# Residual addition and first sum into y moved from GpSimd to VectorE in the epilogue of layer 1, two units reordered

## The chip, the cores and the metric

One Trainium2 chip (trn2), one of its cores. The metric is the device time of one execution in microseconds (us), lower is better; time before: 1396.9 us, the median of three executions.

## What is computed

Two transformer layers on x of shape (8, 256, 256), float32. The reference, cut to what the kernel's stages show:

```python
# layer 1: attention without mask, 16 heads of 128, RMS norm on q and k
qn = rms_norm(einsum('bse,ehd->bshd', ln(x), wq), q_scale)     # k the same, v without norm
a  = einsum('bhqk,bhkd->bqhd', softmax(einsum('bqhd,bkhd->bhqk', qn, kn)), v)
x  = x + ln(einsum('bqhd,hde->bqe', a, wo))                    # x1 = x + z
# layer 2: a transformer block on h0 = ln(x1), normalised and added
h0 = ln(x1)
h  = h0 + attention(ln(h0; ln1_w, ln1_b)) + bo                 # rope, causal, biases
m  = moe(ln(h; ln2_w, ln2_b))                                  # 4 experts, 2 of them weighted
x  = x1 + ln(h + m)
```

`ln` is (v - mean) / sqrt(var + 1e-5) over the last axis. What this case is about is the step between the layers, once for each of the 8 sequences: z = ln(y), x1 = x + z, h0 = ln(x1), the start of layer 2's sum y = h0 + bo, and xn = ln(h0), which is transposed and becomes the input of layer 2.

## The kernel before

The attention of a layer is cut into 32 **units**: a unit U is one group of four heads for one of the 8 sequences; groups are the outer loop, sequences the inner one. Units 0 to 31 are layer 1, 32 to 63 layer 2, and the mixture of experts follows. In unit U an engine does the attention of U and, between its steps, the projections q, k, v of unit V = U + 1, so that TensorE has independent work. Each engine has its own hand-written list of helper calls for a kind of unit, the same for all units of the kind and run in exactly that order; semaphores join the lists. Nothing is reordered at run time: a waiting call holds up all that stands behind it on its engine.

The kinds around the change are `unit_1_epilogue` (units 25 to 30, a loop), `unit_1_last` (unit 31, which projects for the first unit of layer 2) and `unit_2_first` (unit 32). In these eight units the last head group of layer 1 has been summed for sequences 0 to 7, one a unit, and the step between the layers is done for it. On VectorE (DVE) it is three rounds of `epilogue_1_stats(b, k)`, `epilogue_1_mean(b, k)` and `epilogue_1_out(b, k)` for k = 0, 1, 2: statistics, variance, normalised output (z, h0, xn, all in the tile `xn`). GpSimd (POOL) does `ln_power`, the power -1/2 between mean and out (L432), `residual_x1` (L440, res = res + xn, on semaphores z_done and res_in) ahead of round 1, and `start_y` (L447, y = xn + bo, on h0_done) ahead of round 2's output, which overwrites `xn` and waits for it by y_set (L1259). Besides, POOL does the RMS powers (L455, L457) and splits each new weight tile into a high and a low part (`split_high` L425, `split_low` L428).

One attention unit runs as follows, heads h = 0 to 3, pairs of heads by j: TensorE (PE) `transpose_qk(U, j)` (L1917, layer 1 only) into the bank ps_tr; ScalarE (ACT) `copy_qkT` (L653, the high part) and DVE `low_qkT(U, j)` (L1124, the low part); PE `scores(U, h)` (L1949 in layer 1, L1945 in layer 2), where heads 0 and 1 wait for low_qkT 0 and 1, heads 2 and 3 for low_qkT 2 and 3, and head h from 2 on also for `exp_head(U, h - 2)`, which frees the bank; DVE `row_max` (L1175, L1181); ACT `exp_head` (L712); DVE `normalise` (L1192); PE `transpose_probs` (L1963); ACT `copy_probsT` (L677, L679); PE `probs_v` (L1976); ACT `o_high`, DVE `o_low` (L1198, L1204); PE `out_project` (L2005); DVE `add_y` (L1214). `transpose_x` (L2019) turns `xn`, `xT_out` (L766, L770) copies it.

In layer 2 the projections of q and k come out transposed (`project_T`, L1867; v by L1900), ACT adds their bias (`add_bias(V, i)`, L664), and rope follows: the SP queue swaps the two halves of the partitions by two DMAs (`swap_halves`, L295), and DVE does `rotate_a` (L1154, needs the bias), `rotate_b` (L1162, needs the swap) and `rotate_sum` (L1169). PE's scores of layer 2 wait for the sums. SP's order in a unit is: load the v input (L287), the next weight tile (L273), swaps 0 and 1, store x1 (L360, then wait until it has landed), swaps 2 and 3, load the next q input (L282), load the next residual input (L356).

In unit 31 the projections of V = 32 are of this second form, and unit 32 is the first attention of layer 2.

```python
def rotate_b(V, i):
    dve.wait_ge(swap_in[i], 32 * (V - UL) + 32)
def swap_halves(V, i):
    sp.wait_ge(qk_biased, 4 * (V - UL) + i + 1)
def scores(U, h, layer, bank_free=None):
    if layer == 0 and h % 2 == 0:
        pe.wait_ge(qkT_low_done, 4 * U + h + 2)
```

(`layer` 0 is layer 1 of the text, UL is 32.)

## Time and profile before

| | us |
|---|---|
| median of three executions (1396.48 to 1398.28) | 1396.9 |
| the profiled execution | 1397.0 |
| its span in the trace | 1395.0 |
| TensorE busy | 1370.6 (98%) |
| VectorE busy | 1152.5 (83%) |
| ScalarE busy | 951.2 (68%) |
| GpSimd busy | 416.2 (30%) |
| mean granted clock of TensorE | 0.998 |

The span is the time between the first and the last instruction of the trace; the execution's own time is 2.0 us longer. The busy share of TensorE is that of overlapping instructions: a matmul's record runs on while the next has begun, so a short gap ahead of a refilled pipeline does not show as idle, and the time of a unit is best read from start to start. A row of the timeline has its start, its duration, the engine, and in brackets for how long the engine had been idle and what it waited for. Units 25 to 32 lie between 554 and 733 us.

### The profile page before, as it was taken

What the parts mean: (1) busy time and instruction counts of PE and PEld (TensorE: products, weight loads), DVE (VectorE), ACT (ScalarE), POOL (GpSimd) and SP (SyncE); (2) the same over time, 40 slices, a digit from 0 to 9 for tenths busy, and PEclk for the clock granted to TensorE, in tenths of its full rate; (3) what the DMA queues carried; (4) which work ended last, traced back from release to release, by engine and by line L of the source; (5) the groups of instructions that cost most, each with busy time, mean ns of one, the idle gap of its engine ahead of it and who ended that gap; (6) DMA issues with size and microseconds to landing.
All of it is one profiled execution on the core that took longest, in us unless ns stands there. A gap on an engine that the chain in (4) does not pass through costs nothing.

```text
span 1395.0 us, 33558 instructions
## 1 busy us (share of the span) xinstructions
PE 1370.6 (98%) x9299; PEld 1241.7 (89%) x9299; DVE 1152.5 (83%) x3151; ACT 951.2 (68%) x3348; POOL 416.2 (30%) x510
## 2 busy tenths in 40 slices
PE   8999999999999999999999999999999999999997
PEld 7888888888888888888889999999999999998896
DVE  7787787787777777878898888888888888888888
ACT  7677776776776776777766666666666665666884
POOL 4344333333333333565531111111111111111754
PEclk9999999999999999999999999999999999999999
DMA  4211111112112112222244444444444444442112
GB/s 151 91 61 67 54 68 67 53 64 71 53 60 75 53 60 83 76 83 83 83 129 136 135 126 129 130 135 133 131 135 135 131 130 132 115 114 73 31 38 69
DMA packets 77594, 130.59 MB, mean 94 GB/s; under 512 B 10961, under 2 KB 17393, under 8 KB 77553
## 3 DMA queue, kind: packets, MB, share of 16 engines
q1 hardware_dynamic: 77408, 130.00, 30.6%
q8 instruction: 22, 0.36, 0.1%
q14 instruction: 20, 0.16, 0.0%
q10 hardware_dynamic: 144, 0.07, 0.0%
HBM read 26.22 MB, written 4.19 MB: 22 GB/s over the span
## 4 chain that ended last, share of the span: by engine, by line
PE 91%; DVE 4%; ACT 2%; issue 2%; DMA 1%; SPq 0%; ACTq 0%; DVEq 0%; POOL 0%
PE ps_proj L1900 24%; PE ps_proj L1867 13%; PE ps_y L2005 12%; PE ps_tr L1963 7%; PE ps_s L1949 6%; PE ps_s L1945 6%; PE ps_o L1992 5%; PE ps_o L1976 5%; PE ps_tr L1917 4%; PE ps_o L1978 3%; PE ps_proj L2047 2%; PE ps_tr L2073 1%; DVE qkT_low L1124 1%; PE ps_s L2019 1%; PE ps_o L2073 1%
## 5 line engine op out<-in xcount | busy, mean ns | idle before, releaser
L1192 DVE TENSOR_SCALAR probs<-probs,inv_sum 128x256 f32<-128x256 f32 (+1 forms) x512 | 172.1, 378 | 9.1
L712 ACT ACTIVATE probs<-probs,neg_max 128x128 f32<-128x128 f32 (+1 forms) x256 | 114.1, 453 | 93.5 <-DVE neg_max L1181 93.4
L425 POOL CAST w_high<-w_stage (+1 forms) x64 | 40.0, 626 | 427.8 <-DMA w_stage<-in_weights 427.8
L1867 PE MATMUL ps_proj<-xq_high,w_high 128*128 128x256 f32 x512 | 156.9, 307 | 0.0
L2005 PE MATMUL ps_y<-w_high,oT_high 128*128 128x256 f32 (+1 forms) x512 | 149.5, 292 | 1.3 <-DVE oT_low L1204 0.6
L703 ACT ACTIVATE scratch<-ps_proj 128x128 f32<-128x128 f32 x504 | 132.7, 285 | 26.4 <-PE ps_proj L1900 26.4
L1867 PE MATMUL ps_proj<-xq_low,w_high 128*128 128x256 f32 x512 | 144.8, 283 | 0.0
L1867 PE MATMUL ps_proj<-xq_high,w_low 128*128 128x256 f32 x512 | 144.6, 282 | 0.0
L2005 PE MATMUL ps_y<-w_low,oT_high 128*128 128x256 f32 (+1 forms) x512 | 143.7, 281 | 0.0
L2005 PE MATMUL ps_y<-w_high,oT_low 128*128 128x256 f32 (+1 forms) x512 | 143.7, 281 | 0.0
L457 POOL TENSOR_TENSOR rstd_qk<-meansq,minus_half 128x4 f32<-128x4 f32 x128 | 134.8, 1053 | 10.0
L1963 PE MATMUL ps_tr<-ident_sb,probs 128*128 128x128 f32 x896 | 133.2, 273 | 0.1
L455 POOL TENSOR_TENSOR meansq<-sumsq,eps_sum 128x4 f32<-128x4 f32 x128 | 26.5, 207 | 333.3 <-ACT scratch L703 333.3
L712 ACT ACTIVATE probs<-ps_s,neg_max 128x256 f32<-128x256 f32 x256 | 119.2, 482 | 8.7 <-DVE neg_max L1175 8.1
L1963 PEld LDWEIGHTS ps_tr<-ident_sb,probs 128*128 128x128 f32 x896 | 106.9, 140 | 15.1 <-DVE probs L1192 0.9
L653 ACT ACTIVATE qkT_high<-ps_tr,qk_root_sb 128x512 fp32r<-128x512 f32 x128 | 85.2, 692 | 42.0 <-PE ps_tr L1917 41.9
L703 ACT ACTIVATION_READ_ACCUMULATOR scratch<-ps_proj 128x1 f32 x504 | 109.2, 217 | 0.0
L1175 DVE TENSOR_REDUCE neg_max<-ps_s 128x2 f32<-128x512 f32 x128 | 88.0, 687 | 24.8 <-PE ps_s L1949 24.8
L1900 PE MATMUL ps_proj<-w_high,xv_high 128*128 128x512 f32 (+1 forms) x252 | 107.7, 428 | 0.0
L1900 PE MATMUL ps_proj<-w_high,xq_high 128*128 (+1 forms) x248 | 105.5, 426 | 0.0
L2005 PEld LDWEIGHTS ps_y<-w_high,oT_high 128*128 128x128 f32 x512 | 96.5, 189 | 6.4 <-DVE oT_low L1204 3.5
L1124 DVE SCALAR_TENSOR_TENSOR qkT_low<-ps_tr,qk_root_sb,qkT_high 128x512 fp32r<-128x512 f32 x128 | 90.6, 744 | 12.0 <-ACT qkT_high L653 10.5
(235 smaller groups left out, 4551.5 us busy)
## 6 DMA issues: line engine op xcount, KB each, us to landing
w_stage<-in_weights SPq DMA_DIRECT2D x64, 256.0 KB, 2.6
scratch<-rot_a SPq DMA_DIRECT2D x128, 128.0 KB, 2.3
base_sum<-rot_b SPq DMA_DIRECT2D x128, 128.0 KB, 2.3
xq_high<-xT_high SPq DMA_DIRECT2D x63, 256.0 KB, 2.3
xq_low<-xT_low SPq DMA_DIRECT2D x63, 256.0 KB, 2.4
xv_high<-xT_high SPq DMA_DIRECT2D x63, 256.0 KB, 2.3
xv_low<-xT_low SPq DMA_DIRECT2D x63, 256.0 KB, 2.4
res<-in_x SPq DMA_DIRECT2D x14, 256.0 KB, 2.8
```

What stands on the lines that cost most here:

```text
L457: pool.tensor_tensor(rstd_qk[:, i], meansq[:, i], minus_half[:, 0:GH], ALU.pow).then_inc(rstd_qk_done, 1)
L653: act.activation(qkT_of(0, which, pair), ps_tr[j % 2][:], ACT.Copy, scale=qk_root_sb[:, which:which + 1]).then_inc(qkT_high_done, 1)
L703: last = act.activation(scratch[:, i % 2, h * D:(h + 1) * D], src[:, h * D:(h + 1) * D], ACT.Square, accum_out=sumsq[:, i, h:h + 1])
L712: last = act.activation(probs[:, h, t, 0:n], src, ACT.Exp, scale=1.0 if layer == 0 else -1.0, bias=neg_max[:, h, t:t + 1], accum_out=row_s ...
L1124: dve.scalar_tensor_tensor(qkT_of(1, which, pair), ps_tr[j % 2][:], qk_root_sb[:, which:which + 1], qkT_of(0, which, pair).bitcast(F32), A ...
L1175: last = dve.tensor_reduce(neg_max[:, h], ps_s[h % 2][:].rearrange("p (t k) -> p t k", t=NT), axis=X, op=ALU.max, negate=True)
L1192: last = dve.tensor_scalar(probs[:, h, t, 0:n], probs[:, h, t, 0:n], inv_sum[:, h, t:t + 1], None, ALU.mult)
L1867: last = pe.matmul(ps_proj[i % 2][:, hh * T:(hh + 1) * T], w_part[w][:, lo:lo + D], xq_part[a][:, c], start=(hh == 0 and n == 0), stop=(n ...
L1900: last = pe.matmul(dst[:], src[a][:, c, t * P:(t + 1) * P], w_cols(base, 2 * m + c, 0, GW, w), start=(n == 0), stop=(n == 5))
L1945: last = pe.matmul(ps_s[h % 2][:, t * T:t * T + n], qkT_full[:, 0, h, t * P:(t + 1) * P], qkT_full[:, 1, h, 0:n], start=(t == 0), stop=Tru ...
L1963: last = pe.transpose(ps_tr[h % 2][:, k * T + q * P:k * T + (q + 1) * P], probs[:, h, q, k * P:(k + 1) * P], ident_sb[:])
L2005: last = pe.matmul(ps_y[:, t * E:(t + 1) * E], oT_part[a][:, h, t * P:(t + 1) * P], w_cols(base, 6 + h // 2, (h % 2) * E, E, w), start=(h ...
```

## The change

`residual_x1` and `start_y` leave GpSimd's program and become VectorE's, with the same operands and semaphores. In `unit_1_epilogue` (units 25 to 30) nothing else moves: residual_x1 stands right behind `epilogue_1_out(b, 0)` and start_y right behind `epilogue_1_out(b, 1)`. In `unit_1_last` and `unit_2_first` (units 31 and 32) the lists of GpSimd, ScalarE, VectorE and TensorE are also written in another order. SP's list is the same. Not in the diff below: in unit 32 TensorE's `transpose_x` moves from ahead of the last three output projections to ahead of the last two, its second and third output projection and the weighted sums change places with projections and transposes, ScalarE takes `add_bias(V, 0)` right behind the first exponentials, and GpSimd takes `ln_power` of round 0 ahead of split_high and that of round 1 ahead of split_low.

```diff
@@ -437,19 +437,6 @@
-            def residual_x1(b):
...
-            def start_y(b):
...
@@ -493,11 +480,9 @@
                 ln_power(ln + 0)
                 rms_power(V, 0)
                 split_high(U)
-                residual_x1(b)
                 rms_power(V, 1)
                 ln_power(ln + 1)
                 rms_power(V, 2)
-                start_y(b)
                 ln_power(ln + 2)
                 rms_power(V, 3)
                 split_low(U)
...
@@ -507,23 +492,19 @@
 
                 V = U + 1
                 ln_power(ln + 0)
-                residual_x1(b)
                 split_high(U)
                 split_low(U)
                 ln_power(ln + 1)
-                start_y(b)
                 ln_power(ln + 2)
                 xT_low(n, b)
 
             def unit_2_first(U, n, b, ln):
...
@@ -931,42 +912,42 @@
                 V = U + 1
                 copy_qkT(U, 0)
                 copy_qkT(U, 1)
+                add_bias(V, 0, 0)
                 copy_qkT(U, 2)
                 copy_qkT(U, 3)
-                add_bias(V, 0, 0)
                 exp_head(U, 0, 0)
                 exp_head(U, 1, 0)
                 exp_head(U, 2, 0)
+                add_bias(V, 1, 0)
                 copy_probsT(U, 0, 0)
-                add_bias(V, 1, 0)
                 copy_probsT(U, 1, 0)
+                exp_head(U, 3, 0)
+                copy_probsT(U, 2, 0)
+                o_high(U, 0, 0)
                 add_bias(V, 2, 0)
-                exp_head(U, 3, 0)
-                o_high(U, 0, 0)
+                copy_probsT(U, 3, 0)
                 add_bias(V, 3, 0)
-                copy_probsT(U, 2, 0)
-                copy_probsT(U, 3, 0)
                 o_high(U, 1, 0)
+                xT_out(n, b, 0)
                 copy_v(U, 0, V)
                 copy_v(U, 1, V)
-                xT_out(n, b, 0)
...
+
+            def residual_x1(b):
+
+                dve.wait_ge(z_done, b + 1)
+                dve.wait_ge(res_in, 16 * (NB + b) + 16)
+                dve.tensor_tensor(res[:].rearrange("p t e -> p (t e)"), res[:].rearrange("p t e -> p (t e)"),
+                                   xn[:].rearrange("p t e -> p (t e)"), ALU.add).then_inc(x1_ready, 1)
+
+            def start_y(b):
+
+                dve.wait_ge(h0_done, b + 1)
+                dve.tensor_tensor(y[:, bass.ds(b, 1)].rearrange("p b t e -> p (b t) e"), xn[:],
+                                   bo_sb[:].unsqueeze(1).to_broadcast([P, NT, E]), ALU.add).then_inc(y_set, 1)
...
                 epilogue_1_out(b, 0)
+                residual_x1(b)
                 row_max(U, 0, 0)
...
                 epilogue_1_out(b, 1)
+                start_y(b)
                 epilogue_1_stats(b, 2)
...
@@ -1619,76 +1615,80 @@
             def unit_1_last(U, b):
 
                 V = U + 1
+                low_qkT(U, 0)
+                low_qkT(U, 1)
                 epilogue_1_stats(b, 0)
                 epilogue_1_mean(b, 0)
-                low_qkT(U, 0)
-                epilogue_1_out(b, 0)
-                low_qkT(U, 1)
+                row_max(U, 0, 0)
                 low_qkT(U, 2)
-                epilogue_1_stats(b, 1)
-                row_max(U, 0, 0)
+                rotate_b(V, 0)
                 row_max(U, 1, 0)
                 low_qkT(U, 3)
                 normalise(U, 0, 0)
+                epilogue_1_out(b, 0)
+                rotate_a(V, 0)
+                residual_x1(b)
+                row_max(U, 2, 0)
+                normalise(U, 1, 0)
+                epilogue_1_stats(b, 1)
+                normalise(U, 2, 0)
+                row_max(U, 3, 0)
                 epilogue_1_mean(b, 1)
-                row_max(U, 2, 0)
-                rotate_a(V, 0)
-                normalise(U, 1, 0)
-                rotate_b(V, 0)
-                normalise(U, 2, 0)
+                rotate_sum(V, 0)
+                rotate_a(V, 1)
+                normalise(U, 3, 0)
                 epilogue_1_out(b, 1)
-                row_max(U, 3, 0)
+                o_low(U, 0, 0)
                 epilogue_1_stats(b, 2)
-                rotate_sum(V, 0)
-                normalise(U, 3, 0)
+                start_y(b)
+                rotate_b(V, 1)
                 epilogue_1_mean(b, 2)
-                o_low(U, 0, 0)
-                rotate_b(V, 1)
-                rotate_a(V, 1)
+                rotate_sum(V, 1)
                 rotate_a(V, 2)
+                rotate_b(V, 2)
+                o_low(U, 1, 0)
+                rotate_a(V, 3)
                 epilogue_1_out(b, 2)
-                rotate_b(V, 2)
+                rotate_sum(V, 2)
                 rotate_b(V, 3)
-                rotate_a(V, 3)
-                o_low(U, 1, 0)
-                rotate_sum(V, 1)
-                rotate_sum(V, 2)
+                add_y(U)
                 rotate_sum(V, 3)
-                add_y(U)
 
             def unit_2_first(U, b):
 
                 V = U + 1
                 heads = first_head(dve, U)
+                epilogue_1_stats(b, 0)
                 row_max(U, 0, 1)
-                epilogue_1_stats(b, 0)
+                epilogue_1_mean(b, 0)
                 row_max(U, 1, 1)
-                epilogue_1_mean(b, 0)
                 normalise(U, 0, 1)
+                epilogue_1_out(b, 0)
                 row_max(U, 2, 1)
                 normalise(U, 1, 1)
-                epilogue_1_out(b, 0)
+                residual_x1(b)
                 rotate_a(V, 0)
+                epilogue_1_stats(b, 1)
+                normalise(U, 2, 1)
+                epilogue_1_mean(b, 1)
+                rotate_a(V, 1)
+                rotate_b(V, 0)
                 row_max(U, 3, 1)
-                normalise(U, 2, 1)
-                rotate_a(V, 1)
-                epilogue_1_stats(b, 1)
-                normalise(U, 3, 1)
-                epilogue_1_mean(b, 1)
-                rotate_b(V, 0)
-                rotate_b(V, 1)
                 o_low(U, 0, 1, heads)
                 epilogue_1_out(b, 1)
                 rotate_sum(V, 0)
                 epilogue_1_stats(b, 2)
+                normalise(U, 3, 1)
+                rotate_b(V, 1)
                 epilogue_1_mean(b, 2)
+                start_y(b)
                 rotate_sum(V, 1)
                 rotate_b(V, 2)
-                rotate_b(V, 3)
                 epilogue_1_out(b, 2)
-                o_low(U, 1, 1, heads)
                 rotate_a(V, 2)
                 rotate_a(V, 3)
+                o_low(U, 1, 1, heads)
+                rotate_b(V, 3)
                 rotate_sum(V, 2)
                 add_y(U)
                 rotate_sum(V, 3)
...
@@ -2191,30 +2191,30 @@
                 transpose_qk(U, 0)
                 transpose_qk(U, 1)
                 project(V, 0, 1, w_v)
+                scores(U, 0, 0, (xT_copied, xT_count))
                 transpose_qk(U, 2)
                 transpose_qk(U, 3)
-                scores(U, 0, 0, (xT_copied, xT_count))
                 scores(U, 1, 0)
+                scores(U, 2, 0)
+                scores(U, 3, 0)
+                transpose_probs(U, 0, 0)
                 project(V, 1, 1, w_v)
-                scores(U, 2, 0)
-                transpose_probs(U, 0, 0)
-                project(V, 2, 1, w_v)
-                scores(U, 3, 0)
                 transpose_probs(U, 1, 0)
                 probs_v(U, 0, 0)
+                transpose_probs(U, 2, 0)
+                probs_v(U, 1, 0)
+                project(V, 2, 1, w_v)
                 project(V, 3, 1, w_v)
-                probs_v(U, 1, 0)
-                transpose_probs(U, 2, 0)
-                project(V, 4, 1, w_v)
                 transpose_probs(U, 3, 0)
                 probs_v(U, 2, 0)
                 probs_v(U, 3, 0)
-                project(V, 5, 1, w_v)
                 out_project(U, 0, w_u)
-                transpose_x(n, U)
+                project(V, 4, 1, w_v)
                 out_project(U, 1, w_u)
                 out_project(U, 2, w_u)
                 out_project(U, 3, w_u)
+                transpose_x(n, U)
+                project(V, 5, 1, w_v)
...
```


Three places of the orders that come out of it follow. The first is VectorE in a unit of the loop, units 25 to 30, from the output of z on. Before:

```order
L1106 TENSOR_SCALAR xn<-y,mean_var,rstd 128x256 [waits ln_rstd,xT_done]
L1106 TENSOR_SCALAR xn<-y,mean_var,rstd 128x256
L1175 TENSOR_REDUCE neg_max<-ps_s 128x2 [waits s_done]
L1123 REGISTER_ALU
L1124 SCALAR_TENSOR_TENSOR qkT_low<-ps_tr,qk_root_sb,qkT_high 128x512 [waits qkT_high_done]
L1123 REGISTER_ALU
L1124 SCALAR_TENSOR_TENSOR qkT_low<-ps_tr,qk_root_sb,qkT_high 128x512 [waits qkT_high_done]
```


Now (res<-res,xn is residual_x1; the lines of the file have moved by some 20):

```order
L1087 TENSOR_SCALAR xn<-y,mean_var,rstd 128x256 [waits ln_rstd,xT_done]
L1087 TENSOR_SCALAR xn<-y,mean_var,rstd 128x256
L1217 REGISTER_ALU
L1218 ISA [waits z_done]
L1219 TENSOR_TENSOR res<-res,xn 128x512 [waits res_in]
L1156 TENSOR_REDUCE neg_max<-ps_s 128x2 [waits s_done]
L1104 REGISTER_ALU
L1105 SCALAR_TENSOR_TENSOR qkT_low<-ps_tr,qk_root_sb,qkT_high 128x512 [waits qkT_high_done]
```


The addition of the residual stands between the output of z and the first row maximum, ahead of the second pair of low parts.

The second place is VectorE at the start of unit 31, from low_qkT(U, 0) on (qkT_low is low_qkT, neg_max row_max, scratch<-scratch,rope_sb rotate_b). Before, up to low_qkT(U, 3):

```order
L1124 SCALAR_TENSOR_TENSOR qkT_low<-ps_tr,qk_root_sb,qkT_high 128x512 [waits qkT_high_done]
L1106 TENSOR_SCALAR xn<-y,mean_var,rstd 128x256 [waits ln_rstd,xT_done]
L1106 TENSOR_SCALAR xn<-y,mean_var,rstd 128x256
L1124 SCALAR_TENSOR_TENSOR qkT_low<-ps_tr,qk_root_sb,qkT_high 128x512 [waits qkT_high_done] x2
L1240 MEMSET pause 128x1 [waits x1_ready]
L1089 BN_STATS stats<-res 128x6 x2
L1175 TENSOR_REDUCE neg_max<-ps_s 128x2 [waits s_done] x2
L1124 SCALAR_TENSOR_TENSOR qkT_low<-ps_tr,qk_root_sb,qkT_high 128x512 [waits qkT_high_done]
```


Now, up to the same call:

```order
L1105 SCALAR_TENSOR_TENSOR qkT_low<-ps_tr,qk_root_sb,qkT_high 128x512 [waits qkT_high_done,tables_copied]
L1105 SCALAR_TENSOR_TENSOR qkT_low<-ps_tr,qk_root_sb,qkT_high 128x512 [waits qkT_high_done]
L1070 BN_STATS stats<-y 128x6 [waits y_added]
L1070 BN_STATS stats<-y 128x6
L1075 MEMSET pause 128x1 [waits ln_stats]
L1077 BN_AGGR mean_var<-stats 128x2 x2
L1082 TENSOR_SCALAR var_eps<-mean_var 128x2 [waits ln_aggr]
L1156 TENSOR_REDUCE neg_max<-ps_s 128x2 [waits s_done]
L1105 SCALAR_TENSOR_TENSOR qkT_low<-ps_tr,qk_root_sb,qkT_high 128x512 [waits qkT_high_done]
L1143 TENSOR_TENSOR scratch<-scratch,rope_sb 128x512 [waits swap_in0]
L1156 TENSOR_REDUCE neg_max<-ps_s 128x2 [waits s_done]
L1105 SCALAR_TENSOR_TENSOR qkT_low<-ps_tr,qk_root_sb,qkT_high 128x512 [waits qkT_high_done]
```


Low_qkT(U, 3) has come behind rotate_b(V, 0), which waits for the swap by DMA, and behind both row maxima; before, rotate_b(V, 0) stood behind it and two normalisations.

The third is TensorE in the same stretch, one row for each run of matmuls with one destination (ps_tr<-qk is transpose_qk, ps_s scores, ps_proj the projections). Before:

```order
L1867 MATMUL ps_proj0<-xq_high,w_high 128x256
...
L1917 MATMUL ps_tr0<-ident_sb,qk 128x128 x4
L1917 MATMUL ps_tr1<-ident_sb,qk 128x128 x4
L1949 MATMUL ps_s0<-qkT_high 128x256
...
L1949 MATMUL ps_s1<-qkT_high 128x256
...
L1867 MATMUL ps_proj1<-xq_high,w_high 128x256
...
L1949 MATMUL ps_s0<-qkT_high 128x256
...
L1963 MATMUL ps_tr0<-ident_sb,probs 128x128 x4
```


Now:

```order
L1867 MATMUL ps_proj0<-xq_high,w_high 128x256
...
L1949 MATMUL ps_s0<-qkT_high 128x256
...
L1917 MATMUL ps_tr0<-ident_sb,qk 128x128 x4
L1917 MATMUL ps_tr1<-ident_sb,qk 128x128 x4
L1949 MATMUL ps_s1<-qkT_high 128x256
...
L1949 MATMUL ps_s0<-qkT_high 128x256
...
L1949 MATMUL ps_s1<-qkT_high 128x256
...
L1963 MATMUL ps_tr0<-ident_sb,probs 128x128 x4
L1867 MATMUL ps_proj1<-xq_high,w_high 128x256
```


Scores 0 has moved ahead of the second pair of transposes, and scores 2 and 3 now follow scores 1 at once, where the second projection stood.

## Rows read from the trace of the kernel before

**Rows 1.** The page, part 1: busy time of TensorE, its share of the span, instructions

```profile
PE 1370.6 (98%) x9299; PEld 1241.7 (89%) x9299; DVE 1152.5 (83%) x3151; ACT 951.2 (68%) x3348; POOL 416.2 (30%) x510
```

**Rows 2.** Windows of units 27, 31, 32, 33: length, busy time by engine, clock

```profile
598.84:621.02 22.18, 21.93 (x139) 19.06 (x137) 17.88 (x53) 16.53 (x63) 12.88 (x17) 1.00 0.25 83
687.38:710.41 23.03, 22.40 (x161) 20.54 (x160) 21.30 (x59) 16.15 (x40) 7.74 (x9) 1.00 0.47 139
710.41:732.92 22.51, 19.30 (x134) 17.39 (x133) 20.11 (x74) 13.00 (x41) 9.53 (x9) 1.00 0.37 106
732.92:750.83 17.91, 17.91 (x131) 16.86 (x130) 16.33 (x50) 11.36 (x39) 3.55 (x3) 1.00 0.55 161
```

**Rows 3.** Waits of TensorE from 554 to 735 us: total us, times, longest

```profile
PE ps_s L2019 <- DVE xn L1106: 1.8, 1, 1.8
PE ps_tr L1917 <- DVE qkT_low L1124: 1.6, 2, 1.0
```

**Rows 4.** Timeline of unit 27, first half: start, duration, engine [idle before <-releaser]

```profile
601.41 0.73 DVE L1106 TENSOR_SCALAR xn<-y,mean_var,rstd 128x256 f32 x2
602.72 0.69 DVE L1175 TENSOR_REDUCE neg_max<-ps_s 128x2 f32<-128x512 f32 x1 [0.58 <-PE ps_s L1949]
603.33 1.40 DVE L1124 SCALAR_TENSOR_TENSOR qkT_low<-ps_tr,qk_root_sb,qkT_high 128x512 fp32r<-128x512 f32 x2
605.05 0.28 PE L1949 MATMUL ps_s<-qkT_high 128*128 128x256 f32 x1
```

**Rows 5.** Timeline of unit 27, second half

```profile
616.28 0.74 DVE L1106 TENSOR_SCALAR xn<-xn,mean_var,rstd 128x256 f32<-128x256 f32 x2 [0.90 <-POOL rstd L432]
617.06 0.69 DVE L1198 TENSOR_TENSOR oT_low<-ps_o,oT_high 128x512 fp32r<-128x512 f32 x1
617.97 0.36 PE L2005 MATMUL ps_y<-w_high,oT_high 128*128 128x256 f32 x1
```

**Rows 6.** Timeline of unit 31, TensorE

```profile
690.90 0.65 PE L1917 MATMUL ps_tr<-ident_sb,qk 128*128 128x128 f32 x4 [0.61 <-DVE qkT_low L1124]
692.82 0.28 PE L1867 MATMUL ps_proj<-xq_high,w_high 128*128 128x256 f32 x1
```

**Rows 7.** Timeline of unit 31, ScalarE

```profile
688.07 1.26 ACT L653 ACTIVATE qkT_high<-ps_tr,qk_root_sb 128x512 fp32r<-128x512 f32 x2
692.18 0.83 ACT L664 ACTIVATE rot_a<-ps_proj,bias_q_sb 128x256 f32<-128x256 f32 x2
```

**Rows 8.** The page, parts 5 and 6: a group of exponentials, and the first half swap

```profile
L712 ACT ACTIVATE probs<-ps_s,neg_max 128x256 f32<-128x256 f32 x256 | 119.2, 482 | 8.7 <-DVE neg_max L1175 8.1
...
scratch<-rot_a SPq DMA_DIRECT2D x128, 128.0 KB, 2.3
```

**Rows 9.** The instructions of L1169: ns least, median, most

```profile
L1169 DVE TENSOR_TENSOR qk<-qk,scratch x64: 678/684/742, 700.6 to 1278.6; 128x512 f32<-128x512 f32 x64
```

**Rows 10.** Timelines of units 31 and 32, GpSimd

```profile
693.00 1.30 POOL L428 TENSOR_TENSOR w_low<-w_stage,w_high 128x512 fp32r<-128x512 f32 x1
...
713.43 1.29 POOL L428 TENSOR_TENSOR w_low<-w_stage,w_high 128x512 fp32r<-128x512 f32 x1
```

**Rows 11.** Timeline of unit 32, VectorE

```profile
713.62 1.45 DVE L1192 TENSOR_SCALAR probs<-probs,inv_sum 128x128 f32<-128x128 f32 x2
...
715.74 0.55 DVE L1192 TENSOR_SCALAR probs<-probs,inv_sum 128x128 f32<-128x128 f32 x2
```

**Rows 12.** Timeline of unit 32, its last third

```profile
728.91 0.69 DVE L1162 TENSOR_TENSOR base_sum<-base_sum,rope_sb 128x512 f32<-128x512 f32 x1 [2.03 <-DMA base_sum<-rot_b]
730.30 0.66 PE L2019 MATMUL ps_s<-ident_sb,xn 128*128 128x128 f32 x4 [1.85 <-DVE xn L1106]
```

**Rows 13.** Timeline of TensorE, the last matmul of the program

```profile
1386.94 0.28 PE L2073 MATMUL ps_tr<-w_high,w_low 128*128 128x256 f32 x1
```

**Rows 14.** Windows at the end of the program, clock ahead of the DMA columns

```profile
1388.50:1389.00 0.50, 0.00 (x0) 0.00 (x0) 0.47 (x2) 0.00 (x0) 0.50 (x1) 1.00 0.00 0
1389.00:1389.50 0.50, 0.00 (x0) 0.00 (x0) 0.43 (x3) 0.00 (x0) 0.50 (x2) 0.60 0.00 0
```

39 lines of the change are left out of this document (15 added, 24 removed).

## The prediction

> **What bounds the kernel now.** I read the page's busy shares first: TensorE is at 98%, no other engine above 83% [rows 1], so time is lost only where TensorE waits. The windows cut at the starts of the units give each unit's length and show the clock at full level (1.00) in all of them [rows 2]. A loop unit of the epilogue takes 22.18 us, unit 31 takes 23.03, unit 32 takes 22.51, and unit 33, the same work as unit 32 but for one transpose of xn, takes 17.91 with TensorE busy in all of it. Four transposes cost 0.44, so unit 32 holds about 22.51 - 17.91 - 0.44 = 4.2 us of waiting; in unit 31 I count 1.4 us (its matmuls at their pace add up to 21.6). All that this change can win lies in those 5.6 us. The waits of TensorE between 554 and 735 us name two big ones: 1.8 us for xn in unit 32 and 1.6 us in two pieces for low_qkT [rows 3]. GpSimd is never named: its two additions lie beside other work, and taking them away wins nothing by itself.
>
> **Units 25 to 30: two additions more on VectorE, nothing else moved.** An addition of 128x512 on VectorE takes 0.68 us, the next instruction starting about 0.60 after it [rows 9]. residual_x1 comes between the output of z, which ends at 601.41 + 0.73 = 602.14, and the first row maximum, which starts at 602.72 after 0.58 us of waiting for TensorE's scores [rows 4]. That idle time hides nearly all of it: 602.14 + 0.15 for the wait on its own result + 0.60 = 602.89, so the row maximum is 0.17 late. Behind it the queue has no gap: the second pair of low parts ends at 603.33 + 1.40 = 604.73, now 604.90. TensorE's scores 2, which need them, start at 605.05 [rows 4]; a matmul starts 0.2 to 0.25 behind a low part (617.06 + 0.69 = 617.75 to 617.97 in rows 5), so some 0.1 of the 0.17 comes through, and a little for refilling the pipeline. start_y adds 0.6 ahead of the statistics of h0, but behind them scale_qk waits for GpSimd anyway, and the output of xn starts only after 0.90 us of waiting for GpSimd's power [rows 5]; start_y on GpSimd was part of what it waited for. What is left is 0.1 to 0.2 in front of that output and of o_low, which TensorE takes without slack. Per unit I take 0.17 (0 if the small slacks hold, 0.4 if each delay comes through), for six units **+1.0** (0 to 2.4).
>
> **Unit 31: a new wait of TensorE.** The order now puts scores 0 to 3 nearly side by side and the second projection behind them. Scores 2 need low_qkT(3), and on VectorE this stands behind rotate_b(V, 0) and row_max(1). I follow it from the end of unit 30, which stays in place. ScalarE's first two copies take 688.07 to 689.33 [rows 7]. Low parts 0 and 1 follow, to 690.2 (two take 1.40 in rows 4). Scores 0 start at 690.45, the second pair of transposes at 691.2, scores 1 at 692.0, and TensorE is through at 692.8. That is the moment at which it had done the same work before, having lost 0.61 us to its earlier wait [rows 6], and went straight on with the second projection at 692.82 [rows 6]. Now it comes to scores 2 there. ScalarE: add_bias(V, 0) at 689.9 to 690.7 (0.83 in rows 7); the copies for low parts 2 and 3 then end at 692.5 and 693.1. VectorE: low part 2 ends at 693.3. rotate_b(V, 0) needs the swap: two DMAs, the second issued at about 691.3, and 2.3 from issue to landing [rows 8], so 693.6 or somewhat later beside the weight load. It then meets GpSimd: split_low runs from 693.00 to 694.30 [rows 10] and nothing in the new order moves it. At 713.62 two normalising instructions of VectorE, 0.55 together elsewhere in that unit, took 1.45 us, to 715.07, beside such a split from 713.43 to 714.72 [rows 10, 11]: VectorE stood still until GpSimd's instruction ended. I take the same here, so row_max(1) starts at 694.95, low part 3 runs from 695.6 to 696.3 and scores 2 start at 696.5: **3.7 us** of idle TensorE where there was none. Without any wait for swap or GpSimd the serial order alone (rotate_b, row_max, low part from 693.2 on at 0.6, 0.6 and 0.75) gives 695.2 and 2.5 us; with a swap 1.7 us slower than the median it is 4.7.
>
> The Trainium skill, page "SBUF — State Buffer", section "Who interferes with whom", says that a VectorE instruction with two SBUF inputs and a GpSimd instruction that reads SBUF exclude each other, the one that comes second waiting to the end. The trace agrees with waiting to the end, for a single-input instruction (1.45 instead of 0.55); for one with two inputs, as rotate_b is, no row shown here decides. Without that block the wait would be 3.1 us, and the sum below 0.6 lower.
>
> After it the unit runs on ScalarE and VectorE: row_max(2) at 698.8 behind two normalising steps, z, a rotation and residual_x1, exponentials 2 (twice 482 ns and what lies between, 0.9 in all [rows 8]) to 700.4, add_bias(V, 1) to 701.25, and only then the copy that probs_v(0) needs, to 701.85. TensorE, through with the second projection and two transposes at 700.7, waits 1.2 us more, and 0.5 ahead of the second transposes. From there on its own work carries it to 715.5, against 710.41 before: **+5.1** for the unit. Bounds: +1.9 (a stall of 2.5, and the 0.6 us that were lost later in the unit won back) and +6.7 (4.7, and 2.0 for the later waits).
>
> **Unit 32: a gain.** Its last big wait is rotate_b(V, 3), 2.03 us for its swap, with the output of xn behind it and TensorE behind that for 1.85 us [rows 12]. In the new order the rotation stands behind xn and o_low(1), and nothing urgent behind it, so this wait goes, and so does the blocked normalisation of rows 11, since split_low moves behind the second power. Late next is o_low(1): the two output projections that need it now close the unit, and VectorE reaches it behind ten calls from o_low(0) on. Walking all four lists with the durations above I get 1.2 us of waiting there, 0.5 at the first output projection, 0.7 at the third weighted sum, 0.5 at the first two transposes, in all a unit of 21.2 us: **-1.3**. If the short waits vanish it is -3.2 (1.0 of the 4.2 left), if o_low(1) comes as late as the wait it replaces, +0.5.
>
> **The clock.** TensorE's last matmul of the program starts at 1386.94 [rows 13]; the clock is at full level until 1389.00 and falls to the lower one (1.2 GHz) in the next half microsecond, mean 0.60 [rows 14], so 2.2 us after the last work. TensorE's wait of 1.85 us in unit 32 [rows 12] lowered nothing (1.00 in rows 2). A stall of 3.7 us is longer than either, so the clock may fall in it. For how long it then stays down no row shows. If as long after the restart as it took to fall, half of 2 us is lost: **+1.0**, between 0 and 2.9 (half of the 5.8 us for which it is down at the end).
>
> **Sum.** 1.0 + 5.1 - 1.3 + 1.0 = +5.8 us. The profiled execution took 1397.0, the median of the runs is 1396.9: 1396.9 + 5.8 = **1402.7 us**. By the ends of the terms the likeliest case runs from about 1399.5 to 1407.5, as they won't all fall to one side. A measurement of this kernel can tell about 0.2%, 2.8 us, from no change.
>
> **Rivals.**
> 1. *The stall is at its floor and is paid for (no change).* Scores 2 wait 2.5 us, the later 0.6 us are won back, unit 32 wins 2 to 3, the loop costs 0.3, the clock stays. 1396.9 + 1.9 - 2.2 + 0.3 = 1396.9, to 1399.5. For it: the landing of a swap has 2.3 us as its median, and unit 32 has 4.2 us to give. Against it: VectorE's list is serial, and GpSimd's split lies where it lies. Chance 0.19.
> 2. *Faster.* TensorE hardly waits in unit 31 because low part 3 comes in time; this asks for it before 692.6, where I find 696.3, and it would need copies 2 and 3 of ScalarE more than a microsecond earlier and the rotation out of the way. Unit 31 then wins 0.8 of its 1.4, unit 32 3.2: 1396.9 - 4.0 = 1392.9; it decides from a stall of about 0.5 us. Against it stand the order of the calls and the copies, which cannot start before the transposes. Chance 0.08.
> 3. *GpSimd blocks the moved additions in the loop.* start_y stands beside GpSimd's RMS power of about 1.0 us. If an addition that finds GpSimd at work waited for its end, o_low and the output of xn would come 0.9 later in each of six units: +5.4 more, 1408. Against it: of 64 two-input additions of one kind the longest took 0.74 against 0.68 [rows 9]. Chance 0.09. The page of the Trainium skill named above is this rival's rule, as both instructions read SBUF.
>
> **How the numbers follow.** Likeliest, slower by the stall: 0.64; with rival 3 slower by over 0.2% is 0.73. Rival 1 is within 0.2% (0.19), rival 2 faster (0.08). The range takes in the likeliest case and most of rival 1: 1397.3 to 1407.7; it leaves out rival 2 and rival 3's upper part.
>
> **What would show it.** Right: units 25 to 30 at 22.2 to 22.5 us from start to start; in unit 31 a wait of TensorE at its third scores of 2.5 to 4.7 us for qkT_low, with rotate_b ahead of it waiting for DMA or stretched beyond 0.7; unit 31 at 26 to 29 us; no wait of 1.8 us for xn in unit 32, which takes 19.5 to 22. A clock under 1.00 behind the stall shows the fourth term. Wrong: unit 31 under 24.5 us, a loop unit above 22.7, or loss in units where no list changed.

## The result, and the profile after

The changed kernel takes **1406.4 us** (median of five runs, 1403.2 to 1407.3) against 1398.0 for the kernel before (five runs, 1396.5 to 1398.8; the 1396.9 that the prediction starts from is the median of three of them): ratio **1.0054**, 95% interval 1.0042 to 1.0065. The prediction was 1402.7 (1397.3 to 1407.7), slower by over 0.2% with a chance of 0.73. The sign held, and the time lies inside the range, near its upper end; of the 8.4 us lost the sum had 5.8. The execution in the profile took 1406.7 us, with a span of 1404.7 and a mean granted clock of 0.996. One of the twelve executions of the run called e10 below took 3296.5 us, and is left out of its median and ratio.

First the windows of units 27, 31, 32 and 33 of the changed kernel, in the columns of [rows 2]: busy time of TensorE, its weight loads, VectorE, ScalarE, GpSimd, then the granted clock and DMA.

```profile
600.11:622.46 22.35, 22.10 (x137) 19.13 (x136) 18.90 (x55) 16.55 (x63) 11.11 (x15) 1.00 0.24 82
689.47:719.84 30.37, 25.10 (x161) 23.21 (x160) 24.99 (x64) 14.68 (x38) 5.29 (x6) 0.89 0.33 96
719.84:740.61 20.77, 19.55 (x133) 17.41 (x133) 19.04 (x73) 14.26 (x44) 6.26 (x7) 1.00 0.44 127
740.61:758.51 17.90, 17.90 (x131) 16.85 (x130) 16.22 (x50) 11.27 (x39) 3.36 (x3) 1.00 0.55 161
```

A loop unit is 0.17 longer than in [rows 2], unit 31 is 7.34 longer (30.37 for 23.03) at a mean clock of 0.89, unit 32 is 1.74 shorter (20.77 for 22.51). In TensorE's waits between 554 and 745 us (total, times, longest) the 1.8 us for xn of [rows 3] is gone, and low part 3 stands on top:

```profile
PE ps_s L1949 <- DVE qkT_low L1105: 5.4, 8, 3.8
PE ps_tr L1917 <- DVE qkT_low L1105: 1.0, 1, 1.0
PE ps_o L1976 <- ACT probsT L658: 1.0, 1, 1.0
PE ps_y L2005 <- DVE oT_low L1185: 0.7, 2, 0.5
PE ps_o L1976 <- ACT probsT L661: 0.3, 1, 0.3
```

The chain of waits shows what that wait consists of (start, duration, what):

```profile
693.36 2.54 DMA scratch<-rot_a
...
695.92 1.54 DVE scratch L1143
...
698.07 0.67 DVE qkT_low L1105
...
698.78 2.93 PE ps_s L1949 x12
```

The swap lands, rotate_b(V, 0) takes 1.54 us, row_max(1) and low part 3 follow, and TensorE's scores 2 start, 9.31 us after its first transposes of the unit (689.47). Beside it the timeline of VectorE and GpSimd in unit 31:

```profile
695.92 1.54 DVE L1143 TENSOR_TENSOR scratch<-scratch,rope_sb 128x512 f32<-128x512 f32 x1 [0.58 <-DMA scratch<-rot_a]
697.39 0.68 DVE L1156 TENSOR_REDUCE neg_max<-ps_s 128x2 f32<-128x512 f32 x1
697.99 0.73 DVE L1105 SCALAR_TENSOR_TENSOR qkT_low<-ps_tr,qk_root_sb,qkT_high 128x512 fp32r<-128x512 f32 x1
...
695.65 1.26 POOL L428 TENSOR_TENSOR w_low<-w_stage,w_high 128x512 fp32r<-128x512 f32 x1
```

rotate_b started 0.27 us after GpSimd's split_low and ran 0.86 longer than its 0.68 elsewhere. The twelve matmuls of scores 2 and 3 took 2.93 us, since the clock had fallen in the wait (from the first start to the twelfth it is 2.52 us here and 1.41 in e5, at full clock). The windows of half a microsecond (length, TensorE busy, granted clock, DMA) show when it fell and when it rose:

```profile
697.00:697.50 0.50, 0.00 (x0) 1.00 0.00 0
697.50:698.00 0.50, 0.00 (x0) 0.81 0.00 0
698.00:698.50 0.50, 0.00 (x0) 0.50 0.00 0
704.00:704.50 0.50, 0.50 (x5) 0.50 0.00 0
704.50:705.00 0.50, 0.50 (x5) 0.86 0.00 0
```

It was at 1.2 GHz from 697.8 to 704.6, 6.8 us, though TensorE worked all the time from 698.78 on.

Counted from sum to sum into y (VectorE's add_y of each unit, against the profile before), the 9.7 us between the two spans are: 1.2 before the first unit is over, 0.95 in units 25 to 30, 5.6 in units 31 and 32, 0.1 in units 33 to 56, 1.9 in units 57 to 60, and nothing behind. The first of these and the 1.9 had no term in the prediction. Against e3, e9 and e10 below, the 1.9 would be 2.2 to 2.4: the profile before happens to be 0.3 to 0.4 longer than theirs in units 57 to 60, with a normalisation of VectorE in unit 60 that took 1.18 us beside GpSimd's split_low.

### The profile page after: what moved, and what is told of

It is laid out like the page before. It is cut to its first block, busy times and chain, and to the rows that moved or that the text cites. A ratio compares the mean times of both kernels' runs of the same rounds, so it can differ in the third digit from the quotient of the medians.

```text
span 1404.7 us, 33546 instructions
## 1 busy us (share of the span) xinstructions
PE 1375.7 (98%) x9299; PEld 1245.0 (89%) x9299; DVE 1163.9 (83%) x3167; ACT 950.9 (68%) x3348; POOL 400.7 (29%) x494
## 4 chain that ended last, share of the span: by engine, by line
PE 89%; DVE 5%; ACT 2%; issue 2%; DMA 1%; POOL 1%; DVEq 0%; ACTq 0%; SPq 0%; POOLq 0%
PE ps_proj L1900 23%; PE ps_proj L1867 13%; PE ps_y L2005 12%; PE ps_tr L1963 7%; PE ps_s L1949 6%; PE ps_s L1945 6%; PE ps_o L1992 5%; PE ps_o L1976 4%; PE ps_tr L1917 4%; PE ps_o L1978 3%; PE ps_proj L2047 2%; PE ps_tr L2073 1%; PE ps_s L2019 1%; PE ps_o L2073 1%; DVE qkT_low L1105 1%
```

## The experiments

Twelve kernels were run, with 5 to 12 executions each, against the kernel before, whose median was 1397.7 to 1398.2. "Units 31 and 32" and the like are differences from the profile before, counted as above. A ratio's interval reaches 0.0009 to 0.0014 to either side (1.3 to 2.0 us), so where two repairs of 1 to 2 us are compared the traces carry the reading, and the ratios only bound it.

| kernel | median us | ratio (95%) | start | 25 to 30 | 31, 32 | 57 to 60 |
|---|---|---|---|---|---|---|
| changed | 1406.4 | 1.0054 (1.0042 to 1.0065) | 1.2 | 0.95 | 5.6 | 1.9 |
| e1 low part 3 first | 1403.0 | 1.0033 (1.0022 to 1.0044) | 0.9 | 0.9 | 3.7 | 1.2 |
| e2 moves only | 1400.9 | 1.0016 (1.0007 to 1.0025) | 1.5 | 0.8 | 0.3 | 1.7 |
| e3 unit 32 only | 1397.7 | 0.9996 (0.9987 to 1.0005) | 1.2 | 0.0 | 0.3 | -0.3 |
| e4 28 dummies | 1405.9 | 1.0053 (1.0039 to 1.0066) | 0.7 | 0.9 | 5.2 | 3.1 |
| e5 15 dummies | 1405.6 | 1.0052 (1.0039 to 1.0066) | 1.7 | 0.95 | 3.4 | 3.0 |
| e6 projection back | 1405.2 | 1.0052 (1.0039 to 1.0066) | 0.9 | 1.0 | 5.1 | 1.1 |
| e7 split_low late | 1404.9 | 1.0054 (1.0040 to 1.0068) | 1.5 | 0.95 | 3.9 | 1.3 |
| e8 padded before | 1400.1 | 1.0018 (1.0009 to 1.0027) | 1.9 | 0.0 | 0.1 | 1.1 |
| e9 padded late | 1398.5 | 0.9999 (0.9990 to 1.0008) | 1.5 | 0.0 | 0.9 | -0.4 |
| e10 before again | 1398.2 | 1.0000 (0.9991 to 1.0009) | 1.1 | 0.1 | 1.8 | -0.4 |
| e11 e1 and e7 together | 1404.3 | 1.0034 (1.0021 to 1.0047) | 1.7 | 0.7 | 4.6 | 1.2 |
| e12 e11 and dummies | 1403.2 | 1.0033 (1.0021 to 1.0045) | 2.0 | 0.9 | 2.4 | 0.8 |

### e1: low part 3 ahead of the rotation

```diff
 low_qkT(U, 2)
+low_qkT(U, 3)
 rotate_b(V, 0)
 row_max(U, 1, 0)
-low_qkT(U, 3)
 normalise(U, 0, 0)
```

> The changed kernel, with one call moved: in unit 31 VectorE does low_qkT(U, 3) right behind low_qkT(U, 2), ahead of rotate_b(V, 0) and row_max(U, 1). Stall theory: the third scores of unit 31 start about 2.3 us earlier against the start of the unit (low part 3 from 4.3 to 5.0 instead of 8.4 to 9.1), TensorE waits 1.5 instead of 3.8 us there, the clock stays at 1.00 and the 2.9 us of half speed go too: 1401 to 1402.5 us. Theory of the additions (VectorE's two more instructions in eight units make the loss, the order of unit 31 none): no change, 1405 to 1407.

The wait of 3.8 us for low part 3 went, but two others took its place in unit 31, ahead of scores 2 and of scores 3, both for the exponentials that free the bank. TensorE's timeline:

```profile
695.99 0.36 PE L1949 MATMUL ps_s<-qkT_high 128*128 128x256 f32 x1 [1.21 <-ACT probs L693]
...
698.44 0.39 PE L1949 MATMUL ps_s<-qkT_high 128*128 128x256 f32 x1 [1.50 <-ACT probs L693]
```

The exponentials of head 1 wait for row_max(1), which still stands behind rotate_b. Scores 2 start 6.72 us after the start of the unit instead of 9.31. Units 31 and 32 are 2.0 us better than in the changed kernel, part of it because the clock was down for 3.4 us instead of 6.8; it did not stay at 1.00, as the theory had it, and the median is 1403.0 and not at most 1402.5. Some 3.7 us of the loss against the kernel before are left. The order of VectorE's calls does cost this much, but low part 3 is only the first thing behind the rotation.

### e2: the moves without the new order

The loop is as changed; the lists of units 31 and 32 are those of before, with the two additions moved (here of unit 31; GpSimd's list loses both):

```diff
 epilogue_1_out(b, 0)
+residual_x1(b)
 low_qkT(U, 1)
...
 epilogue_1_out(b, 1)
+start_y(b)
 row_max(U, 3, 0)
```

> Both additions on VectorE in all eight units, right behind the outputs of rounds 0 and 1, but with all lists of units 31 and 32 otherwise in the old order. Stall theory: six loop units 0.16 us longer each (+1.0), units 31 and 32 within 1 us of before, no wait above 1.9 us, clock at 1.00: ratio to before 1.0007 to 1.0014, 1398 to 1399.5. Theory of the additions: the whole loss stays, ratio 1.004 or more.

The loop units are each 0.16 longer, just as in the changed kernel, and units 31 and 32 together 0.3. So the new order, and not the two additions, makes the 5.6 us there. The ratio of 1.0016 is more than these 1.1 us; units 57 to 60, whose code the edit leaves alone, give 1.7 more (on these see e8).

### e3: unit 32 alone

The kernel before, with all four lists of unit 32 as changed, of which VectorE's begins:

```diff
+epilogue_1_stats(b, 0)
 row_max(U, 0, 1)
-epilogue_1_stats(b, 0)
+epilogue_1_mean(b, 0)
 row_max(U, 1, 1)
-epilogue_1_mean(b, 0)
 normalise(U, 0, 1)
+epilogue_1_out(b, 0)
```

> The kernel before with unit 32 alone as in the changed kernel (its lists on all four engines, its two additions on VectorE). Stall theory: units 25 to 31 as before, unit 32 1.7 us shorter (20.8 instead of 22.5), clock at 1.00: 1395 to 1396.5, ratio 0.9980 to 0.9993. If unit 32's gain was only the wait made up that unit 31 had caused, there is none: ratio 1.000.

The expected gain is not there: units 31 and 32 are 0.3 us longer than before, ratio 0.9996. The rows tell why. When TensorE begins unit 32's scores at 712.00, VectorE is in the middle of unit 31's rotation sums, which GpSimd's xT_low (from 711.31, 1.45 us) holds up, and the first statistics of unit 32 start 1.94 us after TensorE:

```profile
710.94 2.37 DVE L1167 TENSOR_TENSOR qk<-qk,base_sum 128x512 f32<-128x512 f32 x2
...
713.94 0.43 DVE L1087 BATCH_NORM_STATS2 stats<-y 128x6 f32<-128x256 f32 x1
...
717.37 0.55 PE L1976 MATMUL ps_tr<-ident_sb,probs 128*128 128x128 f32 x3 [1.07 <-DVE probs L1190]
```

In the changed kernel TensorE begins unit 32 at 719.84 and VectorE's statistics start at 719.41, ahead of it. Unit 32's gain there goes with VectorE's head start; behind the old unit 31, which leaves VectorE late, the new order of unit 32 wins nothing. Whether the head start comes from unit 31's stall or from its new order is not separated: in all eight kernels with the new unit 31, unit 32 takes 20.8 us, whether unit 31 takes 27.1 (e12) or 30.4.

### e4 and e5: dummy matmuls in the stall

```diff
 scores(U, 1, 0)
+pe.wait_ge(y_added, U)
+keep_busy(28)
 scores(U, 2, 0)
```

and 15 instead of 28 in e5. keep_busy(n) issues n matmuls whose result is overwritten, and the wait is for the bank that they write.

> The changed kernel with 28 dummy matmuls of 128x128 between the second and the third scores of unit 31, into a bank of ps_y that the next output projection overwrites; the result is the same. They fill about 3 us of the stall. Clock theory: the scores wait until the same moment, but the clock stays at 1.00, so unit 31 is 2.9 us shorter, 1403 to 1404 us. If half speed costs nothing because the unit is bound by ScalarE and VectorE there, no change: 1406.

The clock stayed at 1.00, but the 28 dummies took 6.17 us and held scores 2 up until 11.52 us after the start of the unit. From scores 2 to unit 32 it was 18.4 us, against 21.1 in the changed kernel; as the other engines could run ahead meanwhile, this alone didn't settle the price of the clock. The median is 1405.9, not the 1403 to 1404 of the theory.

> Edit: the changed kernel, with 15 dummy matmuls (of the kind that took 0.22 us each in the run with 28) between scores 1 and scores 2 of unit 31; 3.35 us, so that they end ahead of low part 3 and scores 2 start at the same moment, 9.15 us after the start of the unit. They write a bank that is free then. Theory (the lower clock behind the stall costs 2.6 us of unit 31): the granted clock stays at 1.00, the stretch from scores 2 to the start of unit 32 takes 18.6 us instead of 21.2, ratio 1.0035 (1.0028 to 1.0042). Rival (the clock costs about 1 us, and the run with 28 dummies gained the rest because ScalarE and VectorE caught up while scores 2 were held back by 2.2 us): 20.2 us for the stretch, ratio 1.0047. That the clock costs nothing: 1.0054.

Here scores 2 start 9.16 us after the start of the unit, 0.15 earlier than in the changed kernel (the offsets that the expectations give were read from the chain, and are 0.15 lower), and the clock is at 1.00 in the whole unit. The windows of its units 31 and 32:

```profile
690.25:718.33 28.08, 26.05 (x192) 23.97 (x190) 24.78 (x64) 14.69 (x38) 5.33 (x6) 1.00 0.35 104
718.33:739.19 20.86, 19.61 (x134) 17.48 (x134) 19.05 (x73) 14.37 (x44) 6.32 (x7) 1.00 0.43 127
```

From scores 2 to unit 32 it is 18.9 us and not 21.1: the lower clock costs **2.1 us**, twice the 1 us of the rival, somewhat under the theory's 2.6. Unit 31 as a whole takes 28.08 us and not 30.37. The whole kernel's ratio (1.0052, expected 1.0035) hardly shows it: the median is 0.8 us below that of the changed kernel, and the profile has 1.0 us more in units 57 to 60 and 0.5 at the start. The dummies go with another 1 us there, in e4 also; under e8 it is traced to unit 58.

### e6: real work in the stall

```diff
 scores(U, 1, 0)
+project(V, 1, 1, w_v)
 scores(U, 2, 0)
 scores(U, 3, 0)
 transpose_probs(U, 0, 0)
-project(V, 1, 1, w_v)
```

> Edit: the changed kernel, with project(V, 1) put back between scores 1 and scores 2 of unit 31, where it stood before the change. Its 12 matmuls are 1.4 us of real work in the stall of 3.8. Theory (what the stall costs is idle time plus the lower clock behind it): the wait at scores 2 shrinks to some 2.4 us, scores 2 start at the same 9.15 us, the clock falls less or not at all; unit 31 is 1.5 to 3.5 us shorter, ratio 1.0028 to 1.0042. Rival (behind scores 2 the unit runs on ScalarE and VectorE, so work of TensorE moved ahead only makes its later waits longer): the gain is at most 0.5 us, ratio 1.0050 or more, with the waits for probsT 1 to 1.4 us longer than in the changed kernel.

The rival was right. TensorE's waits in unit 31 are now:

```profile
PE ps_s L1949 <- DVE qkT_low L1105: 2.8, 2, 2.3
PE ps_tr L1963 <- DVE probs L1173: 1.8, 1, 1.8
```

The stall shrank from 3.8 to 2.3 us, and a new one of 1.8 stands where the projection had been. The clock stayed up in the first and fell 2.1 us behind the end of the second, at 704.7 (with a third wait, of 0.89 us, between), for 3.4 us. The two units gained 0.5 us. The longer wait is for VectorE's probabilities, one step ahead of the probsT that the rival names. Behind scores 2 the unit runs at the pace of ScalarE and VectorE, and TensorE's work only chooses which of its waits it fills.

Besides, this profile shows a rotation that GpSimd did not hold up, though GpSimd's list is the changed kernel's:

```profile
696.65 0.69 DVE L1143 TENSOR_TENSOR scratch<-scratch,rope_sb 128x512 f32<-128x512 f32 x1 [1.39 <-DMA scratch<-rot_a]
...
696.76 1.71 POOL L428 TENSOR_TENSOR w_low<-w_stage,w_high 128x512 fp32r<-128x512 f32 x1
```

The swap landed 7.25 us after the start of the unit instead of 6.45, the rotation began 0.11 us ahead of split_low and took 0.69, and it was split_low that took longer, 1.71 instead of 1.26. In e4 it was the same (0.04 us ahead, 0.69 and 1.77).

### e7: the split behind the second power

```diff
 split_high(U)
-split_low(U)
 ln_power(ln + 1)
+split_low(U)
 ln_power(ln + 2)
```

> Edit: the changed kernel, with GpSimd's split_low of unit 31 behind its power of round 1 instead of ahead of it, so that no large GpSimd instruction runs beside rotate_b(V, 0). Theory (GpSimd's split holds up rotate_b, 1.54 us instead of 0.68): rotate_b takes 0.7, scores 2 start 0.8 us earlier (8.3 us after the start of the unit), ratio 1.0045 (1.0035 to 1.0052), unless the split now holds up something else that matters. Rival (the swap's landing alone sets it, or the 1.54 us have another cause): rotate_b still 1.3 us or more, or scores 2 within 0.2 us of 9.15; ratio 1.0054.

The swap landed somewhat later relative to the unit's start than in the changed kernel, and the rotation then ran at its own speed:

```profile
696.70 0.69 DVE L1143 TENSOR_TENSOR scratch<-scratch,rope_sb 128x512 f32<-128x512 f32 x1 [0.85 <-DMA scratch<-rot_a]
```

0.69 us, not 1.54. But the edit isn't shown to be the cause: GpSimd's split_high ran from 696.20 to 696.81 here, as the weight tile had landed late, so that split_low behind it would have come after the rotation's start in the old order too, as in e6. What the traces do show is that the one that begins first runs at its own speed and the other waits: rotation 1.54 and 1.55 us in the changed kernel and in e5, where split_low began 0.27 and 0.25 us ahead of it, and 0.69 in e4, e6 and e7. Scores 2 start 8.74 us after the unit's start (698.71 - 689.97), 0.57 earlier; the other 0.28 went to the later swap. Unit 31 took 28.62 us, 1.75 less than in the changed kernel, but the clock was down for only 3.4 us here, and that is the rest of it. The ratio is the rival's, 1.0054, not the theory's: the whole kernel shows no gain. The mean clock was 0.997 in the profiled execution and 0.996 in three of the other four, so that its short spell of lower clock may not be theirs.

### e8 and e9: padding

```diff
+def pad_x1(b):
+    dve.wait_ge(z_done, b + 1)
+    dve.wait_ge(res_in, 16 * (NB + b) + 16)
+    dve.memset(padding[:, 0], 0.0)
+def pad_y(b):
+    dve.wait_ge(h0_done, b + 1)
+    dve.memset(padding[:, 1], 0.0)
```

The kernel before, with both calls at the places of the moved additions in its three lists (e8), or with six such memsets and nine waits behind the last attention unit (e9).

> Edit: the kernel before, GpSimd's additions left where they were, with tiny memsets and the same waits on VectorE at the places to which the change moves the additions (two instructions and three waits in the loop of units 25 to 30, in unit 31 and in unit 32). It computes the same; VectorE's program has as many instructions as the changed one. Theory (the 1.2 us of unit 57 and 2.0 us of units 57 to 60 together come from where the instructions of the longer program lie, as instruction fetches hold back the swap): unit 57's rotation waits 1.3 us for a swap that lands 6.6 us behind the first issue instead of 5.7, units 57 to 60 together 1.7 to 2.0 us longer, ratio 1.0012 (1.0006 to 1.0018). Rival (they come from the moved additions or from GpSimd's shorter program): units 57 to 60 as before, ratio 1.0001 (0.9996 to 1.0005).

> Edit: the kernel before, with the same number of padding instructions on VectorE as in the padded kernel (6 memsets, 9 waits), but all behind the last attention unit, where nothing waits for them. Theory (it is the shift of the instructions between unit 25 and unit 57 that brings a fetch in front of unit 57's swap): unit 57's rotation waits 0.6 us and takes 0.69 as before, units 57 to 60 within 0.2 us of before, ratio 1.0002 (0.9996 to 1.0008). Rival (the length of the whole program, or the mere run to run spread of these chips, gave the padded kernel its 2.4 us): ratio 1.0012 or more, with the start of the program 1 to 2 us later again or unit 57 again 1.2 us longer.

Both came out on the theory's side: e8 is slower, 1.0018, and e9 the same, 0.9999. In size, e8's units 57 to 60 gave 1.1 us (1.5 against e10), not the 1.7 to 2.0 expected. The rotation of unit 57 in the changed kernel, and the GpSimd instruction that it meets, are:

```profile
1186.56 1.55 DVE L1143 TENSOR_TENSOR base_sum<-base_sum,rope_sb 128x512 f32<-128x512 f32 x1 [1.28 <-DMA base_sum<-rot_b]
...
1186.27 1.30 POOL L438 TENSOR_TENSOR xT_low<-xT_full,xT_high 128x512 f32 x1 [11.31 <-ACT xT_high L751]
```

The same rotation in e8 and in e9:

```profile
1180.73 1.55 DVE L1163 TENSOR_TENSOR base_sum<-base_sum,rope_sb 128x512 f32<-128x512 f32 x1 [1.27 <-DMA base_sum<-rot_b]
```

```profile
1180.70 0.69 DVE L1163 TENSOR_TENSOR base_sum<-base_sum,rope_sb 128x512 f32<-128x512 f32 x1 [0.58 <-DMA base_sum<-rot_b]
```

In before, e3, e9 and e10 this rotation waits 0.57 to 0.60 us for its swap and takes 0.69; in the ten others, whose VectorE program is longer by the six additions or pads ahead of it, it waits 1.26 to 1.61 and takes 1.54 to 1.73. The swap lands later and thereby behind GpSimd's xT_low, which then blocks the rotation as well. The DMA view of these three microseconds has, in the changed kernel,

```profile
q14 instruction: 1, 0.01, 0.6%
...
xq_high<-xT_high SPq DMA_DIRECT2D x1, 256.0 KB, 2.8
```

and in e9 no instruction packet and a median of 2.4 us for the same load. So an instruction fetch runs among the data there. In the 3 us ahead of this rotation all ten traces with the late swap have one such packet and a last swap of 3.2 to 3.4 us, and the four others have no packet and 2.3 us. That the fetch holds the swap back fits all fourteen; no run moves the fetch alone. No view names its engine, but as e8 differs from before in VectorE's program only, it is likely VectorE's.

The same happened once more where TensorE's program is longer. In unit 58 of e4 the rotation and the DMA view of the 4 us around its swap (1203 to 1207) have

```profile
1206.90 1.65 DVE L1143 TENSOR_TENSOR base_sum<-base_sum,rope_sb 128x512 f32<-128x512 f32 x1 [1.51 <-DMA base_sum<-rot_b]
...
q8 instruction: 1, 0.02, 1.4%
```

and e5 has the like (1.22 us of waiting, 1.83 for the rotation); in the changed kernel unit 58 has neither. Against the changed kernel unit 58 is 1.2 us longer in e4 and 0.7 in e5, which has another 0.7 in unit 57: most of the 1 us that goes with the dummies.

The Trainium skill, page "Runtime: NRT & Kernel Launch", section "Instruction fetch mechanics", says that an engine refills its instruction memory in blocks by a DMA queue of its own and that crossing a block's border is "mostly hidden". By that rule the padding would cost next to nothing. The runs differ: it cost 1.1 to 1.5 us of units 57 to 60 (e8 against before and against e9) by way of the late swap.

### e10: the kernel before once more, with no edit

> Edit: none, the kernel before once more, for how much its profile and its median move from one set of runs to another. Theory (the 0.9 to 1.9 us by which every other profile is late at its first unit is spread from execution to execution, and the profile of before happened to be at its low end): the first unit is 0.5 to 2 us later than in the profile of before, all later units as in it, ratio 1.0000 (0.9993 to 1.0007). Rival (each kernel has its own start): the first unit within 0.3 us of before.

The first unit is 1.05 us later than in the profile before, and so it is in every other profile, by 0.7 to 2.0. That term of the 9.7 us need not be the change's: the profile before was at the low end. Unit 32 differed as well, which I had not expected. TensorE's wait for xn and the windows behind it:

```profile
731.84 1.11 PE L2019 MATMUL ps_s<-ident_sb,xn 128*128 128x128 f32 x4 [2.10 <-DVE xn L1106]
```

```profile
732.00:733.00 1.00, 1.00 (x6) 0.50 0.00 0
733.00:734.00 1.00, 1.00 (x6) 0.50 0.00 0
734.00:735.00 1.00, 1.00 (x7) 0.50 0.00 0
735.00:736.00 1.00, 1.00 (x10) 0.92 0.00 0
```

A wait of 2.10 us instead of 1.85 [rows 12], and the clock was down for 3.4 us: unit 32 took 24.05 us instead of 22.51. In e9, whose code is that of before up to the last attention unit, a wait for xn of 1.88 us was enough, and the clock fell only after 1.4 us of work:

```profile
731.74 0.66 PE L2035 MATMUL ps_s<-ident_sb,xn 128*128 128x128 f32 x4 [1.88 <-DVE xn L1107]
```

```profile
732.00:733.00 1.00, 1.00 (x11) 1.00 0.00 0
733.00:734.00 1.00, 1.00 (x7) 0.58 0.00 0
734.00:735.00 1.00, 1.00 (x7) 0.50 0.00 0
```

That is the 0.9 us of its units 31 and 32, and another 0.5 in unit 33. The kernel before pays for its clock too, in some executions.

### e11 and e12: both repairs, and dummies

e11 has the edits of e1 and e7. e12 is e11 with dummies:

```diff
 scores(U, 1, 0)
+pe.wait_ge(y_added, U)
+keep_busy(4)
 scores(U, 2, 0)
+keep_busy(6)
 scores(U, 3, 0)
```

> Edit: the changed kernel, with both repairs of unit 31: low_qkT(3) ahead of rotate_b(V, 0), and GpSimd's split_low behind its power of round 1. Theory (the two causes are the serial queue and the blocked rotation, and they share one stall): less than the sum of the two, as low part 3 no longer stands behind the rotation; only row_max(1) does, so the exponentials come 0.1 to 0.8 us earlier than with the first repair alone (there rotate_b took 0.87); units 31 and 32 together +3.0 to +3.6 us against before, ratio 1.0030 (1.0022 to 1.0038). Rival (the repairs add up, 2.0 and 1.7 us off the 5.6): +1.9 us, ratio 1.0020.

> Edit: the kernel with both repairs, and besides 4 dummy matmuls (0.9 us) ahead of scores 2 and 6 (1.3 us) ahead of scores 3 in unit 31, to fill the two stalls of 1.2 and 1.5 us that are left with the first repair. Theory (the lower clock, seen for 3.3 us behind those two stalls, costs 1.3 to 1.7 us): clock 1.00 throughout unit 31, units 31 and 32 together +1.6 to +2.2 us, ratio 1.0022 (1.0014 to 1.0030). Rival (the engines behind scores 3 set the unit, and the clock's loss is hidden): no more than 0.4 us against the kernel with both repairs.

The repairs don't add up: e11's ratio is that of e1, 1.0034 for 1.0033. In its profile the clock was down for 6.8 us, from within a wait of 1.71 at scores 3, in e1's for 3.4 us, from 0.5 us behind one of 1.50, and that outweighs the shorter rotation (0.69, for 0.87 in e1). e12 kept the clock at 1.00, and its unit 31 takes 27.12 us, against 29.32 in e11; from scores 3 to unit 32 it is 17.9 against 20.0, again 2.1 us for the clock. Units 31 and 32 are 0.2 us above what its theory expected. But the ratio stays at 1.0033; the medians differ by 1.1 us, which these intervals can't tell from nothing. No version here beats the kernel before; e3 equals it.

## Why the prediction held, and where it missed

**What bounds the kernel.** Right. The loss lies where TensorE waits or runs at the lower clock; in the late units too it waits, at most 1.4 us, for VectorE's o_low.

**The loop, +1.0.** Measured +0.95 (0.16 a unit), in e2 +0.8 and with the padding 0.0. The row maximum of unit 27 is 0.17 us late, as the walk had it, and the output of xn still waits for GpSimd, 0.88 us for the 0.90 of [rows 5]. Rival 3 fell: every addition in the loop took 0.69. It was hardly put to the test, though, as most of them began 0.1 to 0.2 us ahead of the RMS powers, and the powers beside start_y took 1.46 us instead of 1.01.

**Unit 31, +5.1.** Right in mechanism and, in the profiled execution, in size. The walk put rotate_b's start 6.2 us after the start of the unit and scores 2 at 9.12; measured 6.45 and 9.31 (6.29 and 9.16 in e5). Some of the closeness is luck. The walk left GpSimd's split_low where it was, 5.6 us after the start, and it came at 6.2 behind a later weight tile; and where the rotation waited for the swap, this landed anywhere from 6.3 (e5) to 7.4 us (e4) after the start, so that rotation and split met in one order in some runs and in the other in others. The idle time was 3.8 us for 3.7, the later waits 1.0 for 1.2 at probs_v(0), and none for 0.5 ahead of the second transposes. With the clock kept up (e5) the unit takes 28.08 - 23.03 = 5.05 us more than before, and with it fallen 30.37 - 23.03 = 7.34. The choice between a rotation blocked by GpSimd and a free one, which the traces of before left open for two SBUF inputs, was decided by its 1.54 us behind the start of split_low, against 0.69 ahead of it (e4, e6). There the Trainium skill's page "SBUF — State Buffer", section "Who interferes with whom", agrees: rotate_b reads two SBUF tiles and, where it came second, waited for the end of GpSimd's instruction.

**Unit 32, -1.3.** Measured -1.74, with waits of 0.2, 0.35 and 0.55 us where the walk had 2.9 in all. But the reason that I gave, the rotation moved off the path, isn't enough: e3 has it too and wins nothing. The gain was there only behind the changed unit 31, which leaves VectorE ahead of TensorE. The two terms were not independent, and that the number came out near is in part luck.

**The clock, +1.0.** This is the step that was mis-sized. It was half of 2 us, by the guess that the clock stays down after the restart for as long as it took to fall. The clock stayed down for 6.8 us, of which TensorE worked in 5.9, and cost **2.1 us** by e5 and by e12, 2.3 with all that differs between the unit in e5 and in the changed kernel; still within the term's bounds of 0 to 2.9. Nor does 1.85 us without a fall make such a wait safe: 2.10 us in e10 and 1.88 in e9 went with one.

**What had no term.** "Loss in units where no list changed" was among the signs of error, and it came: +1.9 us in units 57 to 60. e8 gets 1.1 of it from six memsets and nine waits, e9 shows that their place decides. Of the remaining 0.8, 0.2 lies in unit 58 and 0.6 in unit 59, where a normalisation of VectorE took 1.40 us, beginning 0.23 us behind GpSimd's split_low; e2 has the like (1.26) and e8 not. Why the two meet there is not settled. The padded kernel's median is 2.4 us above that of before (1.3 to 3.8 by the interval), so the length of the new code alone may carry a quarter of the 8.4 us; no run takes the padding's share out of the changed kernel itself.

By the terms as measured, 0.95 + 5.05 + 2.3 - 1.74 = 6.6 us in the units touched, and 1.9 behind them: 8.5, for 8.4 between the medians. The predicted 5.8 fell short by the clock (1.1 to 1.3) and the late units (1.9), and unit 32 gave 0.4 more than forecast. The other 1.1 of the 3.7 us between 1402.7 and 1406.4 is the median of the kernel before, 1398.0 for 1396.9.

## What to carry to other kernels

Where an in-order queue holds a call that waits for a DMA, look at everything behind it, and repair all of it or none: e1 freed one consumer and the next one waited. A stall of a few microseconds on TensorE can cost its length and then, at half speed, 1 to 2 us more; a walk over the lists gave the first to 0.2 us here, and the second wants its own term from a run. Don't credit a unit with a gain that rests on how its neighbour leaves the engines (e3), look at which of two engines comes first before an edit gets the credit for a wait that is gone (e7), and compare a kernel that moves instructions between engines with a padded one of the same length before blaming the moved work.

## What the runs showed of the hardware

- The granted clock fell within waits of TensorE of 3.8 (changed), 3.2 (e7), 2.10 (e10) and 1.71 us (e11, behind one of 1.22). It fell after TensorE had gone on in e1 (0.5 us behind a wait of 1.50), in e9 (1.4 us behind 1.88) and in e6 (2.1 us behind 1.76, with 0.89 between). It stayed up in waits of 2.3 (e6) and 1.85 us (before). The length of the one wait does not tell the cases apart.
- It was down for 3.4 us in e1, e6, e7, e9 and e10, and for 6.8 in the changed kernel and e11, with TensorE at work for most of it. The rest of unit 31 took 2.1 us longer for the 6.8 us (changed against e5, e11 against e12), and 1.0 (e7 against e5) and 1.4 (e1 against e12) for the 3.4. This may be part of why five runs of the changed kernel spread over 4.1 us: three at 1406.4 to 1407.3 had a mean clock of 0.996, and 1403.2 and 1403.4 had 0.997 and 0.998. This is argued, not shown.
- A VectorE instruction with two SBUF inputs of 128x512 took 1.54 to 1.83 us where a GpSimd instruction of 1.26 to 1.30 us had begun 0.02 to 0.31 us ahead of it, and 0.68 to 0.69 where none was at work. Where VectorE's had begun first, by 0.04 and 0.11 us (e4 and e6, unit 31), GpSimd's took 1.77 and 1.71.
- Six memsets and nine waits in VectorE's program, run some 500 us earlier, went with a later swap (from its first issue to the rotation 6.65 us in e8, 5.67 before) and with 1.1 to 1.5 us more in units 57 to 60.
